# Two-block adaLN network on eight cores: attention maxima from 32 rows of bf16 products, other idle matmuls, other orders

**Profiler page.** One profiled execution on the slowest core, in us unless ns is written; L12 is line 12 of the kernel. 1 busy time (PEld: TensorE's weight loads), 2 busy tenths in 40 slices (PEclk: granted clock), 3 DMA queues, 4 the chain that ended last, 5 costly groups with the idle time before them and its releaser, 6 DMA issues. The chain is left out here.

```text
span 235.9 us, 2943 instructions; the slowest of 8 cores (225.4 to 235.9 us)
## 1 busy us (share of the span) xinstructions
PE 195.8 (83%) x982; PEld 152.1 (64%) x982; DVE 167.3 (71%) x317; ACT 126.3 (54%) x206; POOL 82.0 (35%) x74
## 2 busy tenths in 40 slices
PE   0499999999799999999899957565598747998778
PEld 0379879866564598796577746344487625886657
DVE  7648578597733079788541979899989999697131
ACT  5423099793275977699948797481224550310030
POOL 5113050000200007632433784190579629093100
PEclk9999999999855999999959995979589996799677
DMA  4702333698300000000000000000000000000000
GB/s 90 181 6 68 99 99 100 162 272 255 154 3 0 0 0 3 1 0 3 0 0 0 3 0 3 0 0 0 0 1 0 0 0 3 0 0 0 0 25 22
DMA packets 11888, 9.15 MB, mean 39 GB/s; under 512 B 1201, under 2 KB 10850, under 8 KB 11874
## 3 DMA queue, kind: packets, MB, share of 16 engines
q1 hardware_dynamic: 11208, 8.86, 13.5%
q10 hardware_dynamic: 666, 0.11, 0.4%
HBM read 6.35 MB, written 0.26 MB: 28 GB/s over the span
## 5 line engine op out<-in xcount | busy, mean ns | idle before, releaser
L785 PE MATMUL ring<-ht,wgu 128*128 128x256 f32 x128 | 34.5, 421 | 0.3 <-DVE upc L1787 0.2
L785 PEld LDWEIGHTS ring<-ht,wgu 128*128 128x128 f32 x128 | 27.0, 217 | 4.9 <-issue 1.6
L801 PE MATMUL pa<-upc,wdown 128*128 128x256 f32 x64 | 18.8, 435 | 7.8 <-DVE upc L1801 7.8
L840 PE MATMUL pb<-prod,wo 128*128 128x256 f32 x80 | 24.0, 442 | 1.2 <-DVE centb L1673 1.2
L840 PEld LDWEIGHTS pb<-prod,wo 128*128 128x128 f32 x80 | 17.3, 224 | 5.4 <-DVE centb L1673 1.3
L801 PEld LDWEIGHTS pa<-upc,wdown 128*128 128x128 f32 x64 | 13.4, 219 | 11.2 <-DVE upc L1801 9.4
L434 POOL TENSOR_TENSOR prod<-prod,rotors 128x512 f32<-128x512 f32 x12 | 16.8, 1414 | 11.0 <-DVE prod L1852 9.2
L426 POOL TENSOR_TENSOR prod<-o_raw,rotors 128x512 f32<-128x512 f32 x12 | 16.4, 1381 | 12.0 <-ACT o_raw L1285 5.0
L417 POOL TENSOR_TENSOR gsc<-gsc,sc_all 128x512 f32<-128x512 f32 x8 | 10.5, 1326 | 28.4 <-ACT gsc L1258 28.4
L390 POOL TENSOR_TENSOR rstd<-veps,mhalf 128x2 f32<-128x2 f32 x8 | 5.9, 742 | 34.5 <-DVE veps L1667 23.3
L661 PE MATMUL ring<-qk,rotors 128*128 128x256 f32 x64 | 16.5, 417 | 0.4 <-DVE smax L1714 0.4
(11 more groups left out here) (317 smaller groups left out, 448.9 us busy)
## 6 DMA issues: line engine op xcount, KB each, us to landing
wgu<-_L_ffn_gate_up_proj_dram SPq DMA_DIRECT2D x1, 2048.0 KB, 12.6
sc_all<-qk_part SPq DMA_DIRECT2D x18, 64.0 KB
rows<-qk_part SPq DMA_DIRECT2D x18, 64.0 KB
upc<-in_L_wmod_dram SPq DMA_DIRECT2D x2, 384.0 KB, 6.0
wo<-in_L_attn_Wo_dram SPq DMA_DIRECT2D x1, 512.0 KB, 13.8
wk<-in_L_attn_Wk_dram SPq DMA_DIRECT2D x1, 512.0 KB, 6.0
wv<-in_L_attn_Wv_dram SPq DMA_DIRECT2D x1, 512.0 KB, 5.8
x_in<-in_L_attn_x_dram SPq DMA_DIRECT2D x2, 128.0 KB, 4.5
```

The lines of the kernel that those rows point to most:

```text
L785: last = mm(ring[:, n % 2, g * 512 + j * L:g * 512 + (j + 1) * L], lhsT=wgu[:, 2 * n + j, g:2 * D:2], rhs=ht[:, b, :], start=True, stop=Tr ...
L801: last = mm(pa[:, 0:L], lhsT=wdown[:, 2 * n + j, :], rhs=upc[:, n % NU, j * L:(j + 1) * L], start=False, stop=(n == 7 and j == 1), skip_gr ...
L840: last = mm(pb[:, 0:L], lhsT=wo[:, (n - 1) // 2, 2 * c + j, :], rhs=prods[(b * CC + c) % 3][:, n - 1, j * L:(j + 1) * L], start=(c == 0 an ...
```

**Starting point.**

| | before |
| --- | --- |
| median of three runs | 232.75 us (230.96 to 245.03) |
| profiled execution: span of its slowest core (core 6) | 235.9 us |
| spans of the eight cores, profiled execution | 225.4 to 235.9 us |
| PE / DVE / ACT / POOL busy, core 6 | 195.8 / 167.3 / 126.3 / 82.0 us |
| `warm` matmuls (L741), core 6 | 70 recorded instructions, 12.7 us |

**Reference program.**

```python
# block 0
h = layernorm(x) * (1 + ca) + sa
q, k, v = split(h @ Wqkv + bqkv)                      # 16 heads of 8
rel = pad(q @ rel_emb.T)[..., :L]                     # a relative term, shifted by one
attn = softmax((q @ k.T + rel) / sqrt(8))             # 256 x 256 for each head
x = x + ga * ((attn @ v) @ Wout + bout)
h = layernorm(x) * (1 + cb) + sb
x = x + gb * moe(h)                                   # 16 experts, top 4, all computed
# block 1
h = layernorm(x) * (1 + ca) + sa
k, v = h @ Wk, h @ Wv                                 # 16 heads of 64
# two running sums over t with phases: rotors, and exp(i*10*k) with its shifted conjugate
x = x + ga * (mix(cumsum(v * rotor), cumsum(v * conj(k_shifted))) @ Wo)
h = layernorm(x) * (1 + cb) + sb
x = x + gb * (sigmoid(xr @ W_r.T) * (relu(xk @ W_k.T) ** 2 @ W_v.T))
```

**Change tried.** The masked q and its float32 matmuls go, for row 0. The nine bf16 products are laid out in another order: the four of the two leading parts (MAIN) first, on 32 partitions, then the other five (TAIL) on 40. The maxima of both rows come from MAIN alone, by bf16 matmuls of depth 32. The eight transfers of MAIN are issued first, for row 0 six from SyncE and two from ScalarE's queue, for row 1 all from SyncE. The ten of TAIL follow. The maxima only shift the softmax, so they need not be exact.

```diff
+MAIN = ((0, 0), (0, 1), (1, 0), (1, 1))
+TAIL = ((0, 2), (2, 0), (1, 2), (2, 1), (2, 2))
+R1 = HR + len(MAIN) * DH
+KR = R1 + len(TAIL) * DH
...
+        def main_row(eng, b, n, m, r):
+            rows = (q_rows[b], k_rows[b])[n]
+            eng.dma_start(rows[HR + r:R1:len(MAIN), :, :], qk_part[:, b, m, n, :]).then_inc(SET["main" + str(b)], 16)
...
             def spread(b):
-                for m in range(3):
-                    need(sp, "part" + str(m), b, 1)
-                    for o in range(3):
-                        for rows, n, r in ((q_rows[b], 0, m * 3 + o), (k_rows[b], 1, o * 3 + m)):
-                            sp.dma_start(rows[HR + r:KR:9, :, :],
-                                         qk_part[:, b, m, n, :]).then_inc(SET["rows" + str(b)], 16)
+                need(sp, "part0", b, 1)
+                for n, m, r in ((0, 0, 0), (1, 0, 0), (0, 0, 1), (1, 0, 2)):
+                    main_row(sp, b, n, m, r)
+                need(sp, "part1", b, 1)
+                for n, m, r in ((1, 1, 1), (0, 1, 2)) + ((0, 1, 3), (1, 1, 3)) * b:
+                    main_row(sp, b, n, m, r)
+            def spread_rest(b):
...
+                        sp.dma_start(rows[R1 + r:KR:len(TAIL), :, :], qk_part[:, b, m, n, :]).then_inc(SET["rest" + str(b)], 16)
```

```diff
+            load_x(0)
+            load_x(1)
             sp.dma_start(c_in[:, 0, :], c0).then_inc(SET["ld_c"], 16)
...
+            sp.dma_start(wdown[:, :, :], down.rearrange("e i h -> i e h")).then_inc(SET["ld_d"], 16)
             spread(0)
+            spread_rest(0)
             spread(1)
             sp.dma_start(wgu[:, :, :], gup.rearrange("e h f -> h e f")).then_inc(SET["ld_gu"], 16)
-            sp.dma_start(wdown[:, :, :], down.rearrange("e i h -> i e h")).then_inc(SET["ld_d"], 16)
+            spread_rest(1)
```

TensorE:

```diff
-            def scores(b, n):
...
-            def scores_first(b, n):
...
-                    last = mm(ring[:, n % 2, j * L:(j + 1) * L], lhsT=q_head[:, 4 * (n % 4) + j, (n // 4) * P:(n // 4 + 1) * P],
-                              rhs=qk[:, b, 1, :], start=True, stop=True, skip_group_check=True)
+            def first_scores(b, n):
+                if n == 0:
+                    main_landed(b)
...
+                if n >= 2 - b:
+                    need(pe, "s_max", b, n - 1 + b)
...
+                    last = mm(first_bank(b, n)[:, j * L:(j + 1) * L], lhsT=q_rows[b][HR:R1, h, (n // 4) * P:(n // 4 + 1) * P],
+                              rhs=k_rows[b][HR:R1, h, :], start=True, stop=True, skip_group_check=True)
...
+            warm(5, ring[:, 0, 0:512])
+            head_1(0)
+            warm(9, ring[:, 0, 0:512])
...
+            warm(4, ring[:, 0, 0:512])
+            first_scores(0, 0)
+            first_scores(0, 1)
...
-            warm(7, pb_k)
-            warm(4, pb_k)
+            warm(7, side[:, 0:512])
             turn_max(0)
-            warm(6, pb_k)
...
             gate_up(1, 6)
+            warm(4, pb[:, :])
+            gate_up(1, 7)
...
             down_pair(1, 4)
+            warm(9, pb[:, :])
...
             norm_mean(0, "4")
+            warm(5, ring[:, 0, 0:512])
             norm_variance(0, "4")
+            warm(10, ring[:, 0, 0:512])
             norm_deviation(0, "4")
...
             memory_wo(1, 3, 2)
+            warm(5, ring[:, 0, 0:512])
             norm_mean(1, "4")
+            mix_3(0)
+            warm(2, ring[:, 0, 0:512])
             norm_variance(1, "4")
-            warm(5, ring[:, 1, 512:1024])
             norm_deviation(1, "4")
-            mix_3(0)
-            warm(4, ring[:, 1, 512:1024])
+            warm(9, ring[:, 0, 0:512])
             mix_1(1)
+            warm(3, ring[:, 0, 512:1024])
             mix_2(1)
             mix_3(1)
-            warm(8, ring[:, 1, 512:1024])
-            warm(5, ring[:, 1, 512:1024])
```

ScalarE and VectorE: `heads_first` and the sum that made its mask (`head_of`) are gone from both, some waits that stood at the end of a step stand at its users now, and every list is in another order. The head of ScalarE's list, and VectorE's around the maxima:

```diff
             part(0)
-            heads_first(0)
             head_1(1)
+            exp_set()
             part_2(0)
             head_2(1)
+            spread_main(0)
             part(1)
-            exp_set()
             part_2(1)
             angles()
-            heads_hot(1)
             copy_max(0)
```

```diff
             head_6(0)
-            heads_first(0)
             weights()
-            normal(1)
             modulations()
+            head_5(1)
             maxima(0, 0)
-            head_5(1)
             maxima(0, 1)
...
             maxima(0, 5)
-            head_6(1)
-            mix_weights()
             maxima(0, 6)
             maxima(0, 7)
             split_max(0)
+            mix_weights()
+            head_6(1)
             rows_of_max(0)
```

More of the change, by code:

```diff
@@ L276, in mod, with first_bank @@
             return mods[:, k, b:b + 1]
+        def first_bank(b, n):
+            return ring[:, n % 2, :] if b == 0 else side[:, :]
         def spread_bank(b, n):
@@ L329, in spread @@
             def spread(b):
-                for m in range(3):
-                    need(sp, "part" + str(m), b, 1)
-                    for o in range(3):
-                        for rows, n, r in ((q_rows[b], 0, m * 3 + o), (k_rows[b], 1, o * 3 + m)):
-                            sp.dma_start(rows[HR + r:KR:9, :, :],
-                                         qk_part[:, b, m, n, :]).then_inc(SET["rows" + str(b)], 16)
+                need(sp, "part0", b, 1)
[5 more added lines that the diff above has]
+            def spread_rest(b):
+                for r, (i, j) in enumerate(TAIL):
+                    if r == 0:
+                        need(sp, "part2", b, 1)
+                    for rows, n, m in ((q_rows[b], 0, i), (k_rows[b], 1, j)):
+                        sp.dma_start(rows[R1 + r:KR:len(TAIL), :, :], qk_part[:, b, m, n, :]).then_inc(SET["rest" + str(b)], 16)
             def store(b):
@@ L568, in turn_ffn, with main_landed @@
                 last.then_inc(*mark("pe", "ffn_ps"))
+            def main_landed(b):
+                pe.wait_ge(SET["main" + str(b)], 16 * 8)
             def rows_landed(b):
-                pe.wait_ge(SET["rows" + str(b)], 16 * 18)
+                main_landed(b)
+                pe.wait_ge(SET["rest" + str(b)], 16 * 10)
             def mean(b, n, src, src_sem, ps):
@@ L894, in _ @@
             turn_bias()
-            head_1(1)
-            scores_first(0, 0)
             head_3(1)
-            scores_first(0, 1)
-            head_6(1)
-            turn_ffn()
-            head_5(1)
[L902 to L907, removed]
-            warm(7, pb_k)
-            warm(4, pb_k)
+            head_5(1)
+            warm(4, ring[:, 0, 0:512])
+            first_scores(0, 0)
+            first_scores(0, 1)
+            turn_ffn()
+            warm(1, side[:, 512:1024])
+            first_scores(0, 2)
+            first_scores(0, 3)
+            first_scores(0, 4)
+            head_6(1)
+            first_scores(0, 5)
+            first_scores(0, 6)
+            first_scores(0, 7)
+            warm(7, side[:, 0:512])
             turn_max(0)
-            warm(6, pb_k)
-            scores(1, 0)
             scores_t(0, 0)
+            first_scores(1, 0)
+            scores_t(0, 1)
             turn_inv()
-            scores_t(0, 1)
-            scores(1, 1)
             scores_t(0, 2)
+            first_scores(1, 1)
             values(0, 0)
@@ L1107, in load_rest @@
                 act.dma_start(dbias[0:E, :], downb).then_inc(SET["ld_row"], 16)
-            def heads_first(b):
-                need(act, "q_sb", b, 1)
-                act.wait_ge(*upto("dve", "slot_of"))
-                for h in range(12, 16):
-                    last = af(q_head[:, h, :], qk[:, b, 0, :], ACT.Copy, scale=head_of[:, h:h + 1])
-                last.then_inc(*mark("act", "qm3"))
             def heads_hot(b):
@@ L1121, in heads_hot, with spread_main @@
                    ACT.Copy).then_inc(*mark("act", "hot_" + str(b)))
+            def spread_main(b):
+                need(act, "part1", b, 1)
+                main_row(act, b, 0, 1, 3)
+                main_row(act, b, 1, 1, 3)
             def part_2(b):
@@ L1353, in _ @@
             copy_values(0, 1)
+            heads_hot(1)
             attn_tail(0)
@@ L1373, in _ @@
             copy_broadcast(0, 3)
+            attn_tail(1)
             gate_clip(0, 0)
-            copy_values(1, 1)
+            attn_tail_2(1)
+            bend(0, 0)
             gate_clip(0, 1)
-            bend(0, 0)
+            gate_clip(0, 2)
             bend(0, 1)
-            gate_clip(0, 2)
-            attn_tail(1)
+            square(1, "2")
+            gate_clip(0, 3)
             bend(0, 2)
-            attn_tail_2(1)
-            gate_clip(0, 3)
+            rotor_sines()
+            modulate(1, "2")
@@ L1384, in _ @@
+            gate_clip(0, 4)
             bend(0, 3)
-            gate_clip(0, 4)
-            square(1, "2")
+            bend(0, 4)
             gate_clip(0, 5)
-            bend(0, 4)
+            route(1)
             bend(0, 5)
-            modulate(1, "2")
             gate_clip(0, 6)
             bend(0, 6)
-            route(1)
```

(123 more changed lines are left out.)

350 lines of the change are left out of this document (155 added, 195 removed), and 1 row of the table dve.

**Estimate beforehand.** The prediction took the head to be bound by row 0's maxima, for whose last all of the attention waits. It summed 232.75 - 4.4 (maxima) - 1 (end) = 227.3 us, counting zero for the running sums, with a range of 220 to 234.

**Outcome.** New time over old: 0.962, so faster.

| | before | after |
| --- | --- | --- |
| median of six runs each | 232.50 us | 228.13 us (223.26 to 233.72) |
| ratio of the comparable runs | | 0.962, 95% interval 0.9552 to 0.9687 |
| profiled execution: own time; span of its slowest core | not on record; 235.9 us | 223.26; 221.4 us |
| median over the cores: row 0's last maximum ends | 41.3 us | 41.5 us |
| ... row 0's expert output | 111.3 us | 112.7 us |

What follows compares the result with a forecast made beforehand.

Steps and rivals of the forecast that it cites:

- Rearranged running sums on VectorE ... move no work away: I count zero: VectorE, nearly full from 140 to 215 us: reordering gains zero, with an uncertainty of 3 us either way.
- mostly fill waits: New idle matmuls ahead of the last steps: they mostly fill waits; no time was counted for them.
- 4.4 us saved: Head, row 0's maxima: run back to back, the eighth ends near 36.8 us instead of 41.2.
- first maximum wait for the copies: Head, row 0: the maxima wait for eight copies, so the first starts near 26.5 us.
- The 2.5 us for the copies to land: Head: some 2.5 us from ScalarE's last issue, at about 23.5 us, to the first maximum.
- I leave the clock as it is.: Whole kernel: TensorE's granted clock was taken as unchanged in the 227.3 us sum.
- The forecast's own rival: Expert stage: another 10 us at half clock costs 5 us or more, giving 237 us; slower by over 2% had 0.12.
- perhaps 1 us: Kernel end: removing 26 idle instructions of 4.06 us, beside which the store runs, gives perhaps 1 us.

Runs made afterwards that it cites:

- four_back: Changed kernel with the Wo and Wk scaling, ScalarE's rotor passes and 13 end idle matmuls put back, row 1's expert-stage idle matmuls removed; 236.28 us.
- weights_back: Changed kernel with only the scaling of Wo and Wk moved back behind the first row's expert output and centring on VectorE; 236.04 us, ratio 1.0143.
- three_back: Changed kernel with the Wo and Wk scaling and 13 end idle matmuls put back, and row 1's expert-stage idle matmuls removed; 238.38 us.

**Why the prediction was right in its range and wrong in its steps.**

The main cause of the gain is the new order of the engines' lists of steps behind 80 us, and in it the stretch between row 0's and row 1's expert output, which went from 45.8 us to 33.4 or 36.3. With the kernel before and only these later lists changed, the time is 0.9409 of before (0.9364 to 0.9453); with the changed kernel and only these put back it is 1.0655 of before. The forecast of 227.3 us lies close to the measured 228.13, but by luck: the new lists gained some 14 us where nothing was forecast, and the new head lost some 5 where 4.4 were to be gained. By the ratio, 0.962, the kernel gained 3.8%, and the forecast had 2.3%.

- **The step that failed: "Rearranged running sums on VectorE ... move no work away: I count zero".** The later lists as a whole, with the idle matmuls and the end in them, are worth some 14 us behind the old head (the ratio 0.9409). And work did go away: between the two expert outputs VectorE has 24.7 us of it instead of 35.7, 3.9 of the difference being the scaling of two weights. Above all, the forecast asked only how much work VectorE has, not what waits behind each piece. That scaling stood between the centring and the variance of a normalization. With the scaling alone put back, that stretch took 38.7 to 39.5 us. Against 33.4 the step costs 5.4: about half is the wait itself (6.4 us instead of 3.8 from the centring to the normalization's last step), the rest goes with TensorE at 0.50 of its clock afterwards. Against cores of the changed kernel that had half clock too (36.3 us), it costs 2.5.
- **Idle matmuls.** The forecast had them "mostly fill waits" and gave them no value. Taking the 13 in row 1's expert stage out made the kernel 1.7% slower, 4 us. 1.7 us of that lie on that stretch, since 12 down products then took 4.54 us, 3.4 of them at half clock, instead of 2.86.
- **What is left of it.** With the scaling, those idle matmuls and the rotor passes all put back, the stretch is 40.2 to 40.8 us, not 45.8. The remaining 5 us or so lie in the order of the other steps. The traces point to the running sums: before, seven scans stood ahead of row 1's last expert products instead of five, and eight multiplications took 9.6 us instead of 6.2. That is read from the traces and was not tested by a run, so the cause of these 5 us stays open.
- **The maxima, "4.4 us saved": nothing arrived.** Back to back they took 10.3 us, as forecast. With the old order of the loads the last one ended at 36.6 us, where 36.8 was forecast and 41.3 was measured before; the closeness is luck in part. The forecast has the first maximum wait for the copies, and what it waited for was TensorE's list, with four idle matmuls last in it, on all eight cores. The 2.5 us for the copies to land were an estimate that no row gives; before, TensorE's first product of row 1's copies (L645) started 1.7 to 2.0 us after the last of them was issued. Two more things were missed. The change also moved ScalarE's loads ahead of the head marks and of the copy of x, so q and k of row 0 were ready at 20.0 us instead of 16.5 (medians), and the last maximum ended at 41.5. And the clock fell in the head: it was at half for 34 to 51 us ahead of row 0's expert output, against 0 to 14 before. Part of that goes with 14 idle matmuls at TensorE's start: with the old loads it was 31 to 65 us with them and 17 to 27 without, where row 0's expert output came at 107.2 us (median). The other part came with what else is new in the head, the short products among it: the float32 ones had kept TensorE busy (20.59 of 21.00 us between 20 and 41 us, clock 1.00), and with the short ones it was busy for 13.81 of 16.00 us between 20 and 36 us, at 0.74. No run changed the products alone, so that they did it is the author's reading. That head had its last maximum 4.6 us sooner than the old one with the same later lists, and its expert output only 1.1 us sooner. By the ratios the changed head costs 2.2%, some 5 us.
- **"I leave the clock as it is."** The forecast's own rival named half clock as the risk, but in the expert stage; it came in the head and the attention, and in row 1's expert stage the clock rose, from 0.81 on seven cores and 0.89 on one to 1.00 on five and 0.91 on three.
- **The end, "perhaps 1 us".** From VectorE's last step to the end it took 5.1 to 5.3 us on six cores and takes 3.2, so about 2 us. On the other two cores, at full clock, it took 3.6, and with the 13 matmuls put back in the changed kernel 3.6 again (four_back, all eight cores), so 0.4 us is the matmuls' own. The other 1.4 to 1.6 us were there on the six cores that had 3.1 to 3.4 us of half clock behind VectorE's last step, and not on the two that had none.

What makes the clock fall was not shown. Half clock came after a stretch with little work, the one with 1.41 us in 5 (weights_back), but also beside full work: in the kernel with the old loads and the new maxima TensorE was busy for 23.04 of 24.00 us on one core and stayed at 0.50 all the while.

**What to carry to other kernels.**

Read a step's price from who waits behind it in its engine's fixed order, not from the engine's total: a 3.9 us step that nobody waited for cost 2.5 us inside a normalization at equal clock, and 5.4 with the half clock that followed, and where it stands now VectorE still idles 0.77 us behind it. When slow products are replaced by short ones, ask what clock the following stage will be granted; here 1.1 us were left of 4.6 even with the loads in their old order. Look too at idle matmuls that have real ones behind them in the list: here four of them came last before the first maximum. And when a change touches the order of loads, follow the first chain through them before counting what comes later.

**What the runs showed of the hardware.**

- The eight multiplications of the running sums on VectorE with both inputs in SBUF (128x512; L1832 with `o_raw` and L1876 of the kernel before, L1829 and L1876 of the changed one) took longer in every case in which an instruction of GpSimd was already running when they started. Before, over the eight cores, these 40 cases took 1.11 to 1.76 us and the other 24 took 0.68 or 0.69; in the changed kernel 8 took 1.46 to 1.48 us and the other 56 took 0.66 to 0.69. L1876 before shows it at one line: 1.75 us in all 16 cases in which GpSimd's 128x512 multiplication (L417) had begun 0.51 us earlier, 0.69 in all 8 in which that one began 0.05 us later, 0.68 in the 8 with GpSimd idle. The same shape with one input from PSUM (L1867 before) took 0.68 to 0.69 us in 24 cases without GpSimd and 0.66 to 0.69 in 72 beside it, in 52 of which GpSimd had begun first. Why the two kinds differ was not shown: no run changed the place of an input alone.
- A third level of the granted clock, 0.81, stood beside 1.00 and 0.50 for 128 to 133 us in sum on four cores of one profiled execution (three_back), from 87 us on. From row 0's expert output to the end these took 117.7 to 119.9 us, the other four 110.3 to 110.9. The four were cores 0, 1, 4 and 5, two of each die, and the other two of each die had no 0.81 at all. In all seven profiles with this level it came on pairs (cores 0 and 1, 2 and 3, 4 and 5, 6 and 7), starting within 0.3 us on both. What brings it on was not shown.
- Cores with the same program and inputs of one size split into groups. In the changed kernel's profiled execution the clock was at half from between 9.5 and 12.4 us to between 42.6 and 44.9 on six cores and to 58.5 and 59.3 on two, on five of the eight with 3.4 us at full clock in between.
